# Restacking the rows of E, reordering the last stores and loads, and moving part of E times y to GpSimd in a four-stage recurrent kernel

## The diff under test

Each group of 16 rows is loaded by two transfers of 8 rows, into partitions 4 apart (within 32 of them), and the host reorders y and w1 to match. In the second half, groups 8 to 11 are loaded together at group 12, since the weights are split later. All four last stores are issued ahead of the four last loads. GpSimd multiplies the whole first half of E by y, in 16 pieces, while the scan still runs; of the second half VectorE does the even groups of columns and GpSimd the odd ones, on all 128 partitions, each just ahead of the matmuls that read it, once every row has landed. The peaks of x and of the weights are taken earlier and shared by one reduction over the partitions; the scales come at steps 32 and 33, and the weights are split one chunk a step in steps 34 to 46 (before: two a step in steps 25 to 31). The first groups use other PSUM banks, and six of them no longer wait for the scan's last states.

```diff
+E_SECOND = 32 * 7 + 16 * GROUP
+B_BANKS = (6, 7, 2, 3, 4, 5, 0, 1)
...
+            def wait_stored(g):
+                sp.wait_ge(x1_stored[g % 4], 32 * (g // 4 + 1))
+
             def load_e(g, landed):
-                k, at = g // 8, g % 8 * 16
-                rows = x1_rows[16 * g:16 * g + 16, :].rearrange("(t q) n -> q t n", q=GROUP)
-                sp.dma_start(E[at:at + 16, k, :], rows).then_inc(landed, 16)
+                for j in range(2):
+                    at = 64 * j + 32 * (g // 4 % 2) + g % 4
+                    sp.dma_start(E[at:at + 29:4, g // 8, :], x1_rows[16 * g + 8 * j:16 * g + 8 * j + 8, :]
+                                 ).then_inc(landed, 16)
 
             last = T // GROUP - 1
             for g in range(last):
                 store_x1(GROUP * g, GROUP, x1_stored[g % 4])
                 if g >= 1:
-                    if g == 9:
-                        sp.wait_ge(w_lo_ready, CHUNKS)
-                    sp.wait_ge(x1_stored[(g - 1) % 4], 32 * ((g - 1) // 4 + 1))
-                    load_e(g - 1, e_first if g - 1 < 8 else e_early if g - 1 < 12 else e_late)
-            sp.wait_ge(x1_stored[(last - 1) % 4], 32 * ((last - 1) // 4 + 1))
-            load_e(last - 1, e_late)
+                    wait_stored(g - 1)
+                if 1 <= g <= 8:
+                    load_e(g - 1, e_first)
+                if g == 12:
+                    sp.wait_ge(w_lo_ready, CHUNKS)
+                    for late in range(8, 12):
+                        load_e(late, e_second)
+                if g > 12:
+                    load_e(g - 1, e_second)
+            wait_stored(last - 1)
+            load_e(last - 1, e_second)
 
             def load_e_step(j):
                 t = GROUP * last + j
+                at = 64 * (j // 2) + 32 + 16 * (j % 2) + 3
                 sp.wait_ge(last_stored[j], 32)
-                sp.dma_start(E[112 + j:128:4, 1, :], x1_rows[4 * t:4 * t + 4, :]).then_inc(e_late, 16)
+                sp.dma_start(E[at:at + 13:4, 1, :], x1_rows[4 * t:4 * t + 4, :]).then_inc(e_second, 16)
 
             for j in range(GROUP):
                 store_x1(GROUP * last + j, 1, last_stored[j])
-                if j >= 2:
-                    load_e_step(j - 2)
-            load_e_step(2)
-            load_e_step(3)
+            for j in range(GROUP):
+                load_e_step(j)
...
-            pool.wait_ge(w_peaks, 1)
-            pool.partition_all_reduce(peak_all[:, 0:CHUNKS], peak[:, 0:CHUNKS], P, bass.bass_isa.ReduceOp.max
-                                      ).then_inc(w_peaks_shared, 1)
-            pool.wait_ge(x_peak, 1)
-            pool.partition_all_reduce(peak_all[:, XP:], peak[:, XP:], P, bass.bass_isa.ReduceOp.max
-                                      ).then_inc(x_peak_shared, 1)
-
-            pool.wait_ge(e_early, 16 * 4)
-            for g in range(NG // 2):
-                e = E[0:64, 1, g * 1024:(g + 1) * 1024].rearrange("p (l b) -> p l b", b=B)
-                pool.tensor_tensor(e, e, y[0:64, 1, :].unsqueeze(1).to_broadcast([64, 1024 // B, B]), ALU.mult
-                                   ).then_inc(ey_early, 1)
-            pool.wait_ge(e_late, 16 * 7)
+            pool.wait_ge(peaks, 1)
+            pool.partition_all_reduce(peak_all[:, :], peak[:, :], P, bass.bass_isa.ReduceOp.max
+                                      ).then_inc(peaks_shared, 1)
+
+            def modulate(k, g, ready):
+                e = E[:, k, g * 512:(g + 1) * 512].rearrange("p (l b) -> p l b", b=B)
+                pool.tensor_tensor(e, e, y[:, k, :].unsqueeze(1).to_broadcast([P, NL, B]), ALU.mult
+                                   ).then_inc(ready, 1)
+
+            pool.wait_ge(e_first, 32 * 8)
+            for g in range(NG):
+                modulate(0, g, ey_first)
+            pool.wait_ge(e_second, E_SECOND)
             for g in range(1, NG, 2):
-                e = E[64:128, 1, g * 512:(g + 1) * 512].rearrange("p (l b) -> p l b", b=B)
-                pool.tensor_tensor(e, e, y[64:128, 1, :].unsqueeze(1).to_broadcast([64, NL, B]), ALU.mult
-                                   ).then_inc(ey_pool, 1)
+                modulate(1, g, ey_pool)
...
-                dve.wait_ge(w_peaks_shared, 1)
+                dve.wait_ge(peaks_shared, 1)
...
-            def modulate_first(g):
-                if g == 0:
-                    dve.wait_ge(e_first, 16 * 8)
-                e = E[:, 0, g * 512:(g + 1) * 512].rearrange("p (l b) -> p l b", b=B)
-                nc.vector.tensor_tensor(e, e, y[:, 0, :].unsqueeze(1).to_broadcast([P, NL, B]), ALU.mult
-                                        ).then_inc(ey_first, 1)
-
             dve.wait_ge(small_loaded, 16)
             dve.wait_ge(y_loaded, 16)
             input_peak(0)
             for t in range(T):
-                if t % GROUP == 0 and t // GROUP + 1 < T // GROUP:
-                    input_peak(t // GROUP + 1)
+                if t in (0, 2, 4):
+                    input_peak(t // 2 + 1)
                 if t == 5:
                     first_guess()
-                if 8 <= t < 8 + CHUNKS:
-                    weight_peak(t - 8)
-                if t == 24:
+                if 10 <= t <= 16:
+                    weight_peak(2 * (t - 10))
+                    if 2 * (t - 10) + 1 < CHUNKS:
+                        weight_peak(2 * (t - 10) + 1)
+                if 16 <= t < 28:
+                    input_peak(t - 12)
+                if t == 28:
+                    share_peaks()
+                if t == 32:
                     weight_scales()
-                if 24 < t <= 24 + 7:
-                    split_weight(2 * (t - 25))
-                    if 2 * (t - 25) + 1 < CHUNKS:
-                        split_weight(2 * (t - 25) + 1)
-                if t >= T - NG - 3 and t < T - 3:
-                    modulate_first(t - (T - NG - 3))
-                if t == T - 2:
-                    share_input_peak()
-                if t == T - 1:
+                if t == 33:
                     activation_scale()
-                if t % GROUP == 0:
-                    dve.wait_ge(xmax_ready, t // GROUP + 1)
+                if 34 <= t < 34 + CHUNKS:
+                    split_weight(t - 34)
+                dve.wait_ge(xmax_ready, t // GROUP + 1)
                 for f in range(KC):
                     dve.wait_ge(rnn_h[f], t + 1)
                 nc.vector.tensor_tensor(flat(X[:, t, :, :]), flat(X[:, t, :, :]), flat(hT[:, t % 4, :, :]), ALU.add
                                         ).then_inc(x1_ready, 1)
 
-            def modulate_late(g):
-                if g == 0:
-                    dve.wait_ge(e_late, 16 * 7)
-                e = E[64:128, 1, g * 512:(g + 1) * 512].rearrange("p (l b) -> p l b", b=B)
-                nc.vector.tensor_tensor(e, e, y[64:128, 1, :].unsqueeze(1).to_broadcast([64, NL, B]), ALU.mult
+            def modulate(g):
+                e = E[:, 1, g * 512:(g + 1) * 512].rearrange("p (l b) -> p l b", b=B)
+                nc.vector.tensor_tensor(e, e, y[:, 1, :].unsqueeze(1).to_broadcast([P, NL, B]), ALU.mult
                                         ).then_inc(ey_dve, 1)
...
-            modulate_late(0)
+            dve.wait_ge(e_second, E_SECOND)
+            modulate(0)
             for n in range(NG):
                 if n % 2 == 0 and n + 2 < NG:
-                    modulate_late(n + 2)
+                    modulate(n + 2)
                 evacuate(n)
...
+                return mm(banks[B_BANKS[n % 8]][:, :], w1T[:, k, m * P:(m + 1) * P], E[:, k, g * 512:(g + 1) * 512],
+                          k == 0)
 
             pe.wait_ge(ey_first, NG)
             pe.wait_ge(norm_guess, 1)
-            for f in range(KC):
-                pe.wait_ge(rnn_h[f], T)
             for n in range(8):
+                if n == 6:
+                    for f in range(KC):
+                        pe.wait_ge(rnn_h[f], T)
                 modulate(n, 0)
             for n in range(2 * NG):
                 if n >= 8:
                     pe.wait_ge(mod_ready, n - 7)
                     modulate(n, 0)
                 if n < NG:
-                    pe.wait_ge(ey_early, n // 2 + 1)
                     if n % 2 == 0:
...
-    step, part, low = q // 16, q // 4 % 4, q % 4
-    within = 16 * step + 4 * low + part
-    order = np.concatenate([within, P + within])
+    group, row = 4 * (q // 32 % 2) + q % 4, 8 * (q // 64) + q // 4 % 8
+    order = np.concatenate([16 * group + row, P + 16 * group + row])
```

More of the change, by code:

```diff
@@ L128, in build_kernel @@
         e_first = sem("e_first")
-        e_early = sem("e_early")
-        e_late = sem("e_late")
+        e_second = sem("e_second")
         xmax_ready = sem("xmax_ready")
@@ L139, in build_kernel @@
         setup_step = sem("setup_step")
[L140 to L143, removed]
+        w_peaked = sem("w_peaked")
+        peaks = sem("peaks")
+        peaks_shared = sem("peaks_shared")
         scales_ready = sem("scales_ready")
@@ L147, in build_kernel @@
         ey_first = sem("ey_first")
```

(26 more changed lines are left out.)

## The computation

```python
x = x + L0(x, cond)   # h = tanh(x_t @ Wx + h @ Wh + b), 64 steps
x = x + L1(x, cond)   # below
x = x + L2(x, cond)   # gated recurrence, 64 steps; every 4th state goes through tanh(h @ Wp + bp)
x = x + L3(x, cond)   # second gated recurrence, 64 steps

def L1(Efou, y, weight):
    w = weight[:, :, :, 0] * y[:, None, :] / sqrt(in_f)
    w = w * rsqrt(sum(w * w, axis=2, keepdims=True) + 1e-8)
    E = Efou.reshape(b, in_f, img_size)      # a reshape, not a transpose
    return einsum('boi,bil->bol', w, E).reshape(b, img_size, out_f)
```

## The kernel as it stood

| | before |
|---|---|
| median of 3 runs | 751.11 us (750.35 to 754.02) |
| the profiled execution, and its span | 750.82 us, 748.9 us |
| granted TensorE clock, mean | 0.987 |
| first scan on TensorE ends, about | 123.3 us |
| E times w1 ends on TensorE, about | 185 us |

### Its profile

How to read it: one execution, slowest core, us unless ns; L and a number is a source line. 1 busy time by engine, 2 the same in 40 slices (tenths; PEclk the granted TensorE clock), 3 DMA queues, 4 the chain that set the end, 5 groups by cost and what they waited for, 6 DMA issues and landing times.

```text
span 748.9 us, 24975 instructions
## 1 busy us (share of the span) xinstructions
PE 710.1 (95%) x10580; PEld 669.9 (89%) x10580; DVE 514.4 (69%) x1206; ACT 419.1 (56%) x1072; POOL 394.6 (53%) x486
## 2 busy tenths in 40 slices
PE   9999999099999999999999999999999999999995
PEld 9999997034489999999999999999999999999995
DVE  3669574385357777777777777777777777777774
ACT  2333335500056666676666666666666666666663
POOL 1400000951046757676666666666666666666664
PEclk9999999699999999999999999999999999999999
DMA  9944544134320101011010101101010101100010
GB/s 365 379 158 150 184 154 151 51 154 175 142 73 16 45 18 50 19 42 46 23 45 18 44 24 44 45 18 51 17 44 17 52 16 46 44 3 30 3 38 22
DMA packets 44059, 56.40 MB, mean 75 GB/s; under 512 B 2732, under 2 KB 36268, under 8 KB 42924
## 3 DMA queue, kind: packets, MB, share of 16 engines
q1 hardware_dynamic: 43372, 53.75, 20.0%
q10 hardware_dynamic: 576, 1.06, 0.4%
HBM read 29.63 MB, written 25.17 MB: 73 GB/s over the span
## 4 chain that ended last, share of the span: by engine, by line
PE 85%; DVE 7%; DMA 3%; ACT 2%; issue 1%; POOL 1%; SPq 0%; POOLq 0%; ACTq 0%; DVEq 0%
PE bank L681 85%; DMA x_rows<-X 3%; ACT bank L403 2%; DVE E L567 1%; DVE h_hi L588 1%; DVE h_lo L615 1%; DVE p_state L588 1%; DVE W_hi L496 1%; DVE W_lo L499 1%; DMA E<-x_rows 1%; DVE X L560 1%; DVE xmax L504 0%; POOL X L373 0%; DVE mod L577 0%; ACT hT L398 0%
## 5 line engine op out<-in xcount | busy, mean ns | idle before, releaser
L681 PE MATMUL bank<-x_hi,W_hi 128*128 128x128 f16 x1536 | 219.5, 219 | 4.1 <-POOL x_lo L380 2.6
L681 PE MATMUL bank<-x_hi,W_lo 128*128 128x128 f16 x1536 | 219.5, 219 | 0.0
L681 PE MATMUL bank<-h_hi,W_hi 128*128 128x128 f16 x1340 | 185.7, 219 | 0.8
L681 PE MATMUL bank<-h_hi,W_lo 128*128 128x128 f16 x1340 | 185.6, 219 | 0.0
L681 PEld LDWEIGHTS bank<-x_hi,W_hi 128*128 128x128 f16 x1536 | 150.2, 98 | 5.5 <-POOL x_lo L380 3.0
L681 PEld LDWEIGHTS bank<-x_hi,W_lo 128*128 128x128 f16 x1536 | 150.3, 98 | 0.0
L681 PE MATMUL bank<-x_lo,W_hi 128*128 128x128 f16 x1536 | 148.4, 219 | 0.0
L403 ACT ACTIVATE bank<-bank,small,undo_sum 128x128 f32<-128x128 f32 x286 | 106.5, 430 | 69.5 <-PE bank L681 68.7
L681 PEld LDWEIGHTS bank<-h_hi,W_hi 128*128 128x128 f16 x1340 | 130.7, 98 | 3.4 <-DVE h_hi L588 3.4
L681 PE MATMUL bank<-h_lo,W_hi 128*128 128x128 f16 x1340 | 129.6, 219 | 3.5 <-DVE h_lo L615 3.5
L681 PEld LDWEIGHTS bank<-h_hi,W_lo 128*128 128x128 f16 x1340 | 131.1, 98 | 0.0
(11 more groups left out here) (91 smaller groups left out, 1327.3 us busy)
## 6 DMA issues: line engine op xcount, KB each, us to landing
l_rows<-mod SPq DMA_DIRECT2D x32, 256.0 KB, 2.0
L1T<-l_rows SPq DMA_DIRECT2D x64, 128.0 KB, 2.1
x_rows<-X SPq DMA_DIRECT2D x30, 256.0 KB, 6.8
E<-x_rows SPq DMA_DIRECT2D x15, 512.0 KB
out_x<-X SPq DMA_DIRECT2D x15, 512.0 KB, 2.9
X<-in_x SPq DMA_DIRECT2D x3, 2048.0 KB, 25.9
E<-in_w SPq DMA_DIRECT2D x1, 1792.0 KB, 17.2
E<-in_w SPq DMA_DIRECT2D x1, 1536.0 KB, 12.1
```

Source lines behind the costliest of these rows:

```text
L681: return nc.tensor.matmul(dst, lhsT, rhs, start=start, stop=True, skip_group_check=True)
```

## Expected

The path from X's last steps through DRAM to E times y was taken to set the end of the gap before E times w1; 751.1 - 9.5 + 2.5 gave about 744 us, range 739.0 to 749.0 us.

## On the chip

Run time went down by 0.66%.

| | before | after |
|---|---|---|
| median | 752.16 us (5 runs, 750.35 to 754.02) | 746.62 us (5 runs, 746.16 to 748.45) |
| ratio | | 0.9934, 95% interval 0.9915 to 0.9954 |
| profiled execution, span | 750.82 us, 748.9 us | 747.47 us, 745.7 us |
| last addition to X ends | 124.94 us | 133.35 us |
| E complete, VectorE's first product starts | 143.46 us | 145.60 us |

The change made the kernel faster by 5.5 us in the medians (3.2 us between the two profiled spans: the one of before was 1.3 us under its median, the one of after 0.9 us over). Two parts of it work against each other: the first scan ends 8.4 us later, and the stretch behind it, up to where TensorE goes on, is 12.0 us shorter. E times w1 ends on TensorE at 202.15 us before and at 198.57 us after; the "about 185 us" in the table of the kernel before is not its end.

A forecast was written before the change was run, and what follows sets the result against it.

The forecast's parts named there:

- the same two opposite terms: Between first scan and E times w1 about 9.5 us come off; in the scan 2.5 us of stall are given back.
- Two links of the chain shrink, by about 9.5 us: From X's last stores to E times y: shorter store and load queue, and shorter VectorE first product, together about 9.5 us.
- GpSimd's eight odd groups: GpSimd's products behind the complete E: they stay the pace, 11.56 us for eight, on as many columns as before.
- Both the spread of the rows and the order of the last stores shorten the tail: Last addition to complete E: fourth store not behind first load, spread rows drain sooner; 4 to 5 us off.
- VectorE's first product is starved by GpSimd's long products, which ends when that run goes: After the last load: VectorE's 6.34 us product, almost wholly under GpSimd's run, falls to 1.5 us, saving about 5 us.
- GpSimd's products in the scan stall it by 2.5 us: First scan: VectorE needs about 2.8 us a step against 1.79; eight steps lose 8 us, ScalarE's lead hides 5.
- The overlap falls on the later splits: First scan: GpSimd's 16 products, about 1.45 us each, fall on the later splits of the weights.

## Review

### Why the prediction was right, and which terms were mis-sized

The main cause of the measured gain of 5.5 us (752.16 to 746.62 us) is that the stretch between the first scan and E times w1 got 12.0 us shorter: the rows of E are complete 12.25 us after the last addition to X instead of 18.5 us, and GpSimd's run of eight long products, 18.5 us, no longer stands ahead of the products that TensorE needs. Of this, 8.4 us were given back, because GpSimd's products of the first half of E block VectorE in the scan. Between the two traces 3.6 us are left where TensorE goes on with the second half of E (149.93 to 146.35 us), and the work behind it takes as long as before (52.2 us to the end of E times w1 in both).

The forecast was 744 us, from the same two opposite terms, 9.5 us gained and 2.5 us lost. Both were too small, by 2.5 us and 5.9 us, and the two errors go opposite ways: that the total is only 2.6 us off is in part luck.

- *Two links of the chain shrink, by about 9.5 us.* Right, and somewhat too small: the tail, from the last addition to the complete E, went from 18.5 to 12.25 us (forecast: 4 to 5 us off), and VectorE's first product from 6.34 to 0.70 us (forecast: to 1.5 us). GpSimd's eight odd groups behind it kept their length, 11.71 us against 11.56 us, as forecast.
- *Both the spread of the rows and the order of the last stores shorten the tail.* Right. With the rows back in 16 contiguous partitions the tail of the new kernel was 31.4 us and the time 758.0 us; with the stores and loads interleaved again the tail was 15.4 us and the time 750.5 us. The spread matters more than the forecast had it. The likely reason is that the new kernel holds four groups of loads back until the weights are split: four loads of 512 KB at the 116 GB/s measured with contiguous rows make 18 us (an estimate).
- *VectorE's first product is starved by GpSimd's long products, which ends when that run goes.* The amount was right, the mechanism was not the one that counts. With only the transfers changed, rows landed 10 us earlier, VectorE's first product passed in about 0.85 us beside the long products, and the time was the same as before (ratio 0.9996, 0.9984 to 1.0009): TensorE waited 13.5 us for GpSimd's first odd group, queued behind GpSimd's own eight long products. With that run taken out as well the kernel took 736.3 us. So the transfers alone bring nothing; they pay once GpSimd's run is gone. That run taken out alone was not tried; with the old transfers the last row landed at 143.46 us, 8.1 us behind the point where TensorE went on in the run with both.
- *GpSimd's products in the scan stall it by 2.5 us.* This is the mis-sized term: the scan ended 8.4 us later. The forecast doubled VectorE's addition to X and W_lo, the second half of a weight's split, left W_hi, the first half, at its length, and came to 2.8 us a step. Measured were 1.49 us for the addition, 1.49 us for W_hi and 1.64 us for W_lo, 4.5 us a step: each of the three, W_hi with its single tensor among them, waits for a GpSimd product of 1.50 us. With 4.5 us the forecast's own sum comes near: 16 products last 24 us, or 5.3 steps, each 2.7 us over the scan's 1.79 us; that is 14.4 us, less the 5 us by which ScalarE may run ahead, about 9 us. About 6.9 us of the 8.4 us were waits, the rest went with a lower granted clock behind them (0.89 from 100 to 115 us), which the forecast did not have. Two runs show that it is this overlap and not the new schedule of VectorE: with GpSimd held until the weights were split the scan was not late (last addition at 123.76 us, against 124.94 us in the kernel before) and the kernel took 740.1 us; with its products half as long the step fell to 2.88 us and the kernel took 742.2 us. The Trainium skill's page "SBUF — State Buffer", section "Who interferes with whom", counts an instruction with two inputs in SBUF, and one in a mode that uses two ports, among those that GpSimd blocks, and names tensor_scalar, which W_hi is, among those that can enter such a mode; its 1.49 us in place of 0.48 us agree. The 817 ns that the forecast went by was an addition beside a GpSimd instruction of 0.73 to 0.91 us on 256 columns; the new products are on 512.
- *The overlap falls on the later splits.* Right, and the spread of the rows brings it about, together with the later splits: with contiguous rows GpSimd's products started at 90.2 us in place of 80.15 us, when the splits were nearly done, and the scan was on time.

The earlier peaks, the other PSUM banks and the dropped wait for the scan's last states were not tried alone. The first groups of E times w1, which the banks and the wait concern, do not set the time in the kernel after: behind them TensorE still waits 7.2 us for E.

What the change leaves on the table: with the rows spread, the stores ahead and the products of the second half regrouped, but VectorE's work in the scan as it was, the kernel took 736.3 us, 10.3 us less. In the trace 8.1 us of that are the scan and 3.0 us the shorter tail.

### What to carry to other kernels

Where two engines block each other by the instruction, the price of moving work onto one is set by the length of its single instructions and by how many instructions of the other stand beside them, not by its total (here 29.4 us of GpSimd's work in short pieces cost the scan less than 24.0 us in long ones); look for the other engine's slack per step before moving it, or cut the pieces. A transfer that lands earlier pays only if the engine that uses it is free then; look at what that engine has queued ahead of the work, and at what the early landing will start on top of something else.

### What was not expected of the hardware

- 16 rows on 16 contiguous partitions load at 116 GB/s here, and on partitions 4 apart, with the stores among them, in bursts of 270 GB/s and more; with several slow loads queued, SyncE was held 14.8 us in issuing one.
- Beside GpSimd's long products (2.3 to 2.8 us each) VectorE's first product, on 64 partitions and 512 columns, took 6.34 us in the kernel before and about 0.85 us with the transfers changed, where the second took 2.84 us. Why the one of 6.34 us waited for more than one product no run here tells.
- With the waits in the scan the clock fell as well: the granted clock was 0.93 from 75 to 100 us and 0.89 from 100 to 115 us, 1.00 in both before. Behind the first wait of 2.42 us eight matmuls took 2.08 us in place of 1.06 us, as at the lower of the two levels (1.2 and 2.4 GHz). How much it fell differed between kernels with the same waits: with the last stores and loads interleaved again it was 0.93 and 1.00 in the two stretches, and the scan ended 1.8 us earlier.
